# Decays, running sums and exponentials of a segment scan in PSUM, with the decays spread over their columns by the scalar engine

## The chip, the core and the metric

The kernel runs on one core of a Trainium2 chip. The metric is the device time of one execution in microseconds (us). The engines are PE (TensorE), DVE (VectorE), ACT (ScalarE), POOL (GpSimd) and SP (SyncE, which only issues transfers here).

## What is computed

A block of a network on x of 32 images, 64 channels, 48 x 48 pixels (73,728 tokens of 64 values). First a per-image product of pixels with pixels, then a graph attention over 262,144 edges plus one self loop per token, whose output gates four small networks:

```python
x = x + conv(_ln_c(x))              # per image: s = relu(xn^T xn)**2, out = s applied to Wc x + bc
t = tokens(x);  y = _ln_t(t)
h = (y @ W_gat).reshape(M, 4, 4)    # M = 73728, 4 heads of 4 values
e = leaky_relu(a_src[src] + a_dst[dst], 0.2)          # one per edge and head
ee = exp(e - segment_max(e, dst)[dst])
denom = segment_sum(ee, dst)
agg = segment_sum(h[src] * (ee / denom[dst]), dst) + b_gat
scores = layernorm(agg).mean over heads;  w = softmax(top 2 of 4)
t = t + sum_e gate_e * (gelu(y @ W1[e] + b1[e]) @ W2[e] + b2[e])
```

The change lies in the segment maximum and the segment sums.

## The kernel before, in words

The program runs through four stages. It sorts the edges by destination. It then computes the 32 images, and for each stores a table of 24 values per token in memory (16 values of h, 4 source and 4 destination scores). Then comes the segment stage, and last the stage that combines the four networks, image by image.

The sorted list of 335,872 edges and loops is cut into 8 groups of 128 rows (partitions) of W = 328 entries, and each row into 4 pieces of CW = 82. So there are 32 chunks, k = 0 to 31, four per group.

POOL gathers the table's rows for a chunk with 82 indirect transfers (L1080), each of 128 rows of 24 values, and has at most four of them under way. When 10 gathers of the next chunk are out it stores the gathered chunk to memory (L1087). A group's gathers wait until the table holds the images that the group needs (L1091). The last group, chunks 28 to 31 with 328 gathers, needs the last image.

SP loads a stored chunk into the tile got (L975, two buffers), and stores it back when DVE has put the results into it (L980).

DVE begins with chunk 0 only when the image stage is over (L1607), and takes the chunks one behind the other in one order, L1659 to L1692. For each chunk it forms the scores (L1671 to L1675), runs a scan for the running maximum MF of each segment (L1676), and forms two exponents in X: that of the decay, which scales the running sum when the maximum rises or a segment starts, and that of the entry (L1678 to L1680). ACT takes both exponentials in one instruction into FX (L1433), while DVE waits (L1681). DVE then copies the decay of each of 4 heads to 5 columns of G0 (L1682), copies the entry's weight into the fifth column of G1 (L1683), multiplies the four values of each head by it into G1's other columns (L1685, four times), and runs the scan of 20 columns (L1688): S = G0 * previous S + G1. The result goes to got with its axes turned (L1690), and the maximum after it (L1691). A chunk's last sums are carried into the next chunk's first column of G1 (L1665).

After chunk 31 the rows' tails are joined (L1693 to L1736) and POOL gathers the segments' results for the last stage (L1133). In the image stage DVE squares tiles at L1584 while POOL gathers for the groups 0 to 6. In the last stage DVE forms hg (L1823) and res (L1813), each from one input in PSUM and one in SBUF, and carry is copied from PSUM at L1723.

Of the kernel before, what the change touches and what calls it, by code (L numbers as in the profile page):

```python
# [13 lines left out]
F32 = mybir.dt.float32  # L14
# [4 lines left out]
ALU = mybir.AluOpType  # L19
ACT = mybir.ActivationFunctionType  # L20
AX = mybir.AxisListType

P = 128
# [14 lines left out]
def kernel_program(nc, x, Wc, bc, Wg, att_s, att_d, b_gat, gamma, beta, W1, b1, W2, b2, edges, out):  # L38
# [25 lines left out]
    with ExitStack() as ctx:  # L64
        def sb(name, shape, dt=F32):
            return ctx.enter_context(nc.sbuf_tensor(name, shape, dt))
        n.last = sb("last", [P, 1])
        n.lasti = sb("lasti", [P, 1], I32)
        n.ident = sb("ident", [P, P])
        n.need = sb("need", [1, n.G], I32)  # L70
        sort_edges(nc, n, edges)
        flow(nc, n, Wc, bc, Wg, att_s, att_d, b_gat, gamma, beta, W1, b1, W2, b2)
# [494 lines left out]
def flow(nc, n, Wc, bc, Wg, att_s, att_d, b_gat, gamma, beta, W1, b1, W2, b2):  # L567
    B, C, NP, HE, NH, NX = n.B, n.C, n.NP, n.HE, n.NH, n.NX
# [17 lines left out]
    NC5 = NH * (NX + 1)  # L586
    G, W, CW = n.G, n.W, n.CW
# [14 lines left out]
    with ExitStack() as ctx, ExitStack() as early, ExitStack() as late:  # L602
# [3 lines left out]
        def sem(name):  # L606
            return ctx.enter_context(nc.semaphore(name))
# [7 lines left out]
        def ph(name, shape, dt=F32):  # L615
            return late.enter_context(nc.sbuf_tensor(name, shape, dt))
# [74 lines left out]
        D1 = ph("D1", [P, NH, CW + 1])  # L691
        MF = ph("MF", [P, NH, CW + 1])
        X = ph("X", [P, 2, NH, CW])
        FX = ph("FX", [P, 2, NH, CW])
        G0 = ph("G0", [P, NH, NX + 1, CW + 1])
        G1 = ph("G1", [P, NH, NX + 1, CW + 1])
        S = ph("S", [P, NH, NX + 1, CW + 1])
        tails = ph("tails", [P, 3, G, NC5])
        first = ph("firstend", [P, G])
        heads_st = ph("heads_st", [P, G])  # L700
# [106 lines left out]
        vq = sem("vq")  # L807
        v_exp = sem("v_exp")
        a_exp = sem("a_exp")
        v_rows = sem("v_rows")  # L810
        seg_out = [sem("seg_out0"), sem("seg_out1")]
        v_tails = sem("v_tails")
# [506 lines left out]
        def _(act):  # L1319
# [110 lines left out]
            act.wait_ge(img_done, 1)  # L1430
            with act.Fori(0, NK) as k:
                act.wait_ge(v_exp, k + 1)
                act.activation(FX[:, :, :, :].rearrange("p a h j -> p (a h j)"), X[:, :, :, :].rearrange("p a h j -> p (a h j)"), ACT.Exp).then_inc(a_exp, 1)  # L1433
            for k in range(3):
                act.wait_ge(pe_tails, k + 1)
                act.activation(rt[:, k, :], turn_ps[:, k, :], ACT.Copy).then_inc(a_tails, 1)
# [40 lines left out]
        def _(dve):  # L1477
# [135 lines left out]
            def set_up(ins):  # L1613

                done[0] += 1
                ins.then_inc(v_set, 1)
                dve.wait_ge(v_set, done[0])
# [14 lines left out]
            dve.memset(MF[:, :, CW:CW + 1], NEG)  # L1632
            dve.memset(G0[:, :, :, 0:1], 0.0)
            dve.memset(Mo[:, 0:1], NEG)
            dve.memset(So[:, 0:1], 0.0)
            set_up(dve.memset(S[:, :, :, CW:CW + 1], 0.0))
            dve.wait_ge(c_rdy, 3)
# [5 lines left out]
            with dve.Fori(0, G // 2) as it:  # L1643
                for par in range(2):
                    q = it * 2 + par
                    cnt = [0]

                    def link(ins):

                        cnt[0] += 1  # L1650
                        ins.then_inc(vq, 1)
                        dve.wait_ge(vq, q * (NL * KCH + GL) + cnt[0])
                    one = lambda t: t[:, bass.ds(q, 1)]
                    dve.wait_ge(g_in[par], 32 * (it + 1))
                    for c in range(KCH):
                        k = q * KCH + c
                        st = stg[:, par, c * CW:(c + 1) * CW].unsqueeze(1).to_broadcast([P, NH, CW])
                        if c == 0:
                            dve.memset(D1[:, :, 0:1], NEG)  # L1659
                            dve.memset(G1[:, :, :, 0:1], 0.0)  # L1660
                            dve.wait_ge(ad_rdy, q + 1)
                            dve.tensor_copy(A1[:, :, 0:1].rearrange("p h a -> p a h"), adh[:, bass.ds(q, 1), HE + NH:HE + 2 * NH])
                        else:
                            dve.tensor_copy(D1[:, :, 0:1], MF[:, :, CW:CW + 1])
                            dve.tensor_copy(G1[:, :, :, 0:1], S[:, :, :, CW:CW + 1])  # L1665
                            dve.tensor_copy(A1[:, :, 0:1], AD[:, :, CW:CW + 1])
                        dve.tensor_scalar(D0[:, :, 1:CW + 1], st, NEG, None, ALU.mult)
                        dve.tensor_scalar(A0[:, :, 1:CW + 1], st, -1.0, 1.0, ALU.mult, ALU.add)
                        dve.wait_ge(got_in[c % 2], q * (8 * KCH) + (c // 2 + 1) * 16)
                        r = got[:, c % 2, :, :]  # L1670
                        link(dve.tensor_tensor(A1[:, :, 1:CW + 1], r[:, :, HE + NH:HE + 2 * NH].rearrange("p j h -> p h j"), st, ALU.mult))  # L1671
                        link(dve.tensor_tensor_scan(AD[:, :, :].rearrange("p h j -> p (h j)"), A0[:, :, :].rearrange("p h j -> p (h j)"),
                                                    A1[:, :, :].rearrange("p h j -> p (h j)"), 0.0, ALU.mult, ALU.add))
                        link(dve.tensor_tensor(ee[:, :, :], r[:, :, HE:HE + NH].rearrange("p j h -> p h j"), AD[:, :, 1:CW + 1], ALU.add))
                        link(dve.scalar_tensor_tensor(D1[:, :, 1:CW + 1], ee[:, :, :], 0.2, ee[:, :, :], ALU.mult, ALU.max))  # L1675
                        link(dve.tensor_tensor_scan(MF[:, :, :].rearrange("p h j -> p (h j)"), D0[:, :, :].rearrange("p h j -> p (h j)"),  # L1676
                                                    D1[:, :, :].rearrange("p h j -> p (h j)"), NEG, ALU.add, ALU.max))
                        link(dve.tensor_tensor(X[:, 0, :, :], MF[:, :, 0:CW], D0[:, :, 1:CW + 1], ALU.add))  # L1678
                        link(dve.tensor_tensor(X[:, 0, :, :], X[:, 0, :, :], MF[:, :, 1:CW + 1], ALU.subtract))
                        dve.tensor_tensor(X[:, 1, :, :], D1[:, :, 1:CW + 1], MF[:, :, 1:CW + 1], ALU.subtract).then_inc(v_exp, 1)  # L1680
                        dve.wait_ge(a_exp, k + 1)  # L1681
                        dve.tensor_copy(G0[:, :, :, 1:CW + 1], FX[:, 0, :, :].unsqueeze(2).to_broadcast([P, NH, NX + 1, CW]))  # L1682
                        dve.tensor_copy(G1[:, :, NX, 1:CW + 1], FX[:, 1, :, :])  # L1683
                        for h in range(NH):
                            last = dve.tensor_tensor(G1[:, h, 0:NX, 1:CW + 1], r[:, :, h * NX:(h + 1) * NX].rearrange("p j e -> p e j"),  # L1685
                                                     FX[:, 1, h, :].unsqueeze(1).to_broadcast([P, NX, CW]), ALU.mult)
                        link(last)
                        link(dve.tensor_tensor_scan(S[:, :, :, :].rearrange("p h e j -> p (h e j)"), G0[:, :, :, :].rearrange("p h e j -> p (h e j)"),  # L1688
                                                    G1[:, :, :, :].rearrange("p h e j -> p (h e j)"), 0.0, ALU.mult, ALU.add))
                        dve.tensor_copy(r[:, :, 0:NC5], S[:, :, :, :].rearrange("p h e j -> p (h e) j")[:, :, 1:CW + 1].rearrange("p c j -> p j c"))  # L1690
                        dve.tensor_copy(r[:, :, NC5:RW], MF[:, :, 1:CW + 1].rearrange("p h j -> p j h")).then_inc(v_rows, 1)  # L1691
                        dve.wait_ge(v_rows, k + 1)  # L1692
                    dve.tensor_copy(tails[:, 0, bass.ds(q, 1), :].rearrange("p a c -> p (a c)"), S[:, :, :, CW:CW + 1].rearrange("p h e a -> p (h e a)"))  # L1693
                    dve.tensor_copy(tails[:, 1, bass.ds(q, 1), :].rearrange("p a (h e) -> p (a h) e", e=NX + 1),
                                    MF[:, :, CW:CW + 1].to_broadcast([P, NH, NX + 1]))
                    dve.tensor_copy(one(heads_st), stg[:, par, 0:1])
                    dve.tensor_reduce(one(any_st), stg[:, par, :], AX.X, ALU.max)
                    link(dve.tensor_scalar(far[:, :], endg[:, par, :], -FAR, FAR, ALU.mult, ALU.add))
                    link(dve.tensor_tensor(far[:, :], far[:, :], offs[:, :], ALU.add))
                    link(dve.tensor_reduce(one(first), far[:, :], AX.X, ALU.min))  # L1700
                    dve.sem_inc(g_free, 1)
                    assert cnt[0] == NL * KCH + GL, cnt
# [149 lines left out]
```

## Time and profile before

| what | us |
|---|---|
| median of 3 runs (9629.45 to 9663.77) | 9639.11 |
| the profiled execution | 9653.17 |
| its span, first to last instruction | 9651.3 |
| DVE busy | 4179.5 |
| POOL busy | 3393.6 |
| PE busy | 4358.1 |

No engine is busy for half of the span, since the stages have different limits. The span must therefore be read by stage: sorting to about 1280 us, images to about 7320, segments to about 7985, and the rest. A row of the timeline gives the start in us from the span's start, the duration in us, engine, line, operation and tiles, and in brackets how long the engine was idle before it and what ended that. A row of groups gives busy time in us and the mean of one in ns behind the first bar.

### The profile page before, as it was taken

How to read it: one execution, taken by the hardware profiler on the slowest of the kernel's cores; microseconds unless marked ns; L12 is line 12 of the kernel's file. 1: busy time of each engine (PE TensorE's matmuls, PEld its weight loads, DVE VectorE, ACT ScalarE, POOL GpSimd, SP SyncE). 2: the span in 40 equal slices, each digit the busy share in tenths (PEclk: the TensorE clock that was granted, in tenths of full speed). 3: DMA queues.
4: the chain of work that ended last, by engine and by line, in shares of the span. 5: the costliest groups of instructions: out<-in, count | busy, mean ns of one | idle time of the engine just before them, and what ended most of it. 6: DMA issues, size and time to landing. Idle time of an engine off the chain costs nothing.

```text
span 9651.3 us, 67440 instructions
## 1 busy us (share of the span) xinstructions
PE 4358.1 (45%) x19408; PEld 1405.3 (15%) x19408; DVE 4179.5 (43%) x4795; ACT 2870.2 (30%) x3766; POOL 3393.6 (35%) x3444
## 2 busy tenths in 40 slices
PE   0011039991111111111169318999992003776777
PEld 0011013330000000000023102333331001111112
DVE  8999965550000000000035104555557973444445
ACT  0000057770000000000047206777772101333333
POOL 2000000007667666667620660000005874333331
PEclk9855569995555555555589659999996555666668
DMA  0000001111111111111111110010112331111112
GB/s 38 0 0 0 13 20 30 28 31 18 20 22 18 21 17 19 22 17 25 17 22 28 25 20 27 26 31 27 31 30 91 129 105 29 44 44 44 37 44 47
DMA packets 287256, 303.47 MB, mean 31 GB/s; under 512 B 178301, under 2 KB 242024, under 8 KB 286184
## 3 DMA queue, kind: packets, MB, share of 16 engines
q1 hardware_dynamic: 145848, 226.51, 7.7%
q0 software_dynamic: 107840, 72.05, 5.6%
q10 hardware_dynamic: 33280, 1.18, 0.2%
q8 instruction: 167, 2.74, 0.1%
q14 instruction: 121, 0.99, 0.0%
HBM read 139.76 MB, written 140.87 MB: 29 GB/s over the span
## 4 chain that ended last, share of the span: by engine, by line
another core or an unknown queue 33%; PE 32%; issue 9%; POOL 5%; DVE 4%; ACT 3%; DMA 1%; DVEq 0%; ACTq 0%; SPq 0%; POOLq 0%
PE acc L1209 11%; PE gram L1228 6%; POOL rows L1080 5%; PE gram L1229 5%; PE up L1301 3%; PE eacc L1289 3%; PE gb L1309 2%; ACT rel L1396 1%; PE misc L1156 1%; PE misc L1183 1%; DVE hg L1823 1%; ACT hid L1464 1%; PE misc L1195 0%; DVE tk L1528 0%
## 5 line engine op out<-in xcount | busy, mean ns | idle before, releaser
L1080 POOL DMA_INDIRECT rows<-htab_d,cidx x2624 | 2713.8, 1034 | 1065.4 <-issue 896.4
L1584 DVE TENSOR_TENSOR s<-rel 128x1024 f32<-128x1024 f32 (+1 forms) x960 | 1071.0, 1118 | 4189.6 <-issue 2606.3
L1396 ACT ACTIVATE rel<-gram 128x1024 f32<-128x1024 f32 (+1 forms) x1440 | 1344.2, 939 | 3692.4 <-remote 2696.3
L1228 PE MATMUL gram<-hl 128*128 128x512 f16 (+1 forms) x2880 | 1087.1, 382 | 1906.1 <-issue 1642.6
L1209 PE MATMUL acc<-s,gT 128*64 128x512 f32 (+1 forms) x5760 | 1567.2, 609 | 120.3 <-issue 120.3
L1229 PE MATMUL gram<-hl,lh 128*128 128x512 f16 (+1 forms) x2880 | 1077.4, 379 | 0.2 <-issue 0.2
L1093 POOL DMA_INDIRECT adh<-htab_d,heads x8 | 7.7, 962 | 2767.1 <-DMA htab_d<-hx 2763.7
L1823 DVE TENSOR_TENSOR hg<-gb,hid 128x768 f32<-128x768 f32 x384 | 367.4, 957 | 837.8 <-ACT hid L1464 561.3
L1228 PEld LDWEIGHTS gram<-hl 128*128 128x128 f16 x2880 | 289.1, 100 | 2962.0 <-issue 2427.4
L1464 ACT ACTIVATE hid<-up,b1t 128x768 f32<-128x768 f32 x384 | 342.9, 900 | 1049.9 <-PE up L1301 580.3
L1133 POOL DMA_INDIRECT R<-seg_d,nidx x576 | 548.3, 952 | 191.9 <-issue 168.2
L241 PE MATMUL turned<-ident,edges 128*128 128x128 f32 x544 | 100.5, 367 | 1006.9 <-DVEq L358 1006.9
L1301 PE MATMUL up<-tne,w 64*128 64x384 f32 x1536 | 484.5, 718 | 0.6 <-DVEq L1724 0.6
L1309 PE MATMUL gb<-ge,pick 8*128 8x384 f16 x768 | 247.9, 412 | 516.4 <-DVE hg L1823 333.9
L1401 ACT ACTIVATE s<-rel 128x1024 f32<-128x1024 f32 (+1 forms) x480 | 466.4, 972 | 20.1
L1045 POOL MEMSET mean<- 64x64 f32 x1 | 0.1, 144 | 1273.1 <-POOLq L90 1273.1
L1289 PE MATMUL eacc<-hg,w 128*64 128x384 f32 x1536 | 442.9, 665 | 0.8 <-DVE hg L1823 0.8
L308 DVE TENSOR_TENSOR edges<-edges 128x2048 f32<-128x2048 f32 (+1 forms) x204 | 412.0, 2020 | 34.9 <-ACT edges L259 27.6
L1209 PEld LDWEIGHTS acc<-s,gT 128*64 128x64 f32 x5760 | 306.6, 141 | 740.4 <-issue 706.6
L309 DVE TENSOR_TENSOR edges<-edges 128x2048 f32<-128x2048 f32 (+1 forms) x204 | 410.6, 2013 | 0.0
L259 ACT ACTIVATE edges<-turned 128x1024 f32<-128x1024 f32 x68 | 67.9, 1024 | 935.8 <-PE turned L241 935.6
L1229 PEld LDWEIGHTS gram<-hl,lh 128*128 128x128 f16 x2880 | 292.6, 102 | 158.3 <-issue 29.2
(330 smaller groups left out, 3910.1 us busy)
## 6 DMA issues: line engine op xcount, KB each, us to landing
rows<-htab_d,cidx POOLq DMA_INDIRECT x2624
raw_d<-rows POOLq DMA_DIRECT2D x32, 984.0 KB
got<-raw_d SPq DMA_DIRECT2D x32, 984.0 KB
seg_d<-got SPq DMA_DIRECT2D x32, 984.0 KB, 3.9
lh<-hl SPq DMA_DIRECT2D x64, 288.0 KB
x_d<-x SPq DMA_DIRECT2D x32, 576.0 KB
tn_d<-tf SPq DMA_DIRECT2D x32, 576.0 KB
tne<-tn_d SPq DMA_DIRECT2D x32, 576.0 KB
```

Of the source, the lines that this page charges most:

```text
L1080: pool.indirect_dma_start(out=rows[:, c % 2, j, :], out_offset=None, in_=n.htab, in_offset=bass.IndirectOffsetOnAxis(ap=cidx[:, c % 2, j:j ...
L1133: pool.indirect_dma_start(out=R[:, par, j, :], out_offset=None, in_=n.seg, in_offset=bass.IndirectOffsetOnAxis(ap=nidx[:, par, j:j + 1], a ...
L1209: last = pe.matmul(acc[(par + c) % 2][j * C:(j + 1) * C, 0:w], gT[:, par, 2 * k + j, :], s2[:, u % SLOTS, j * w:(j + 1) * w], start=k == 0 ...
L1228: pe.matmul(bank[:, j, 0:w], hl[:, par, pixels], hl[:, par, o:o + w], start=True, stop=False)
L1229: last = pe.matmul(bank[:, j, 0:w], lh[:, par, pixels], hl[:, par, o:o + w], start=False, stop=True)
L1289: last = pe.matmul(bank[h * C:(h + 1) * C, 0:EW], w2[:, k, :], hg[:, (i + 0) % 2, h, :], start=False, stop=k == NX - 1)
L1301: last = pe.matmul(up[i % 2][:, h, 0:EW], w1[rows_, k, :], tne[rows_, par, cp * EW:(cp + 1) * EW], start=True, stop=True)
L1309: last = pe.matmul(gb[:, h, 0:EW], pick[:, k, :], g[0:2 * NX, par, o:o + EW], start=True, stop=True)
L1396: act.activation(rel[:, t % RELS, 0:2 * w].rearrange("p (j x) -> p j x", j=2), gram[(par + t) % 2][:, :, 0:w], ACT.Relu, scale=1.0 / SPLIT ...
L1401: act.activation(s2[:, t % SLOTS, 0:2 * w], rel[:, t % RELS, 0:2 * w], ACT.Square).then_inc(a_s2, 1)
L1584: dve.tensor_tensor(s2[:, t % SLOTS, 0:2 * w], rel[:, t % RELS, 0:2 * w], rel[:, t % RELS, 0:2 * w], ALU.mult).then_inc(v_s2, 1)
L1823: dve.tensor_tensor(hg[:, i % 2, :, :], gb[:, :, 0:EW], hid[:, i % 2, :, :], ALU.mult).then_inc(v_hg, 1)
```

## The change

FX, G0 and S move from SBUF into one PSUM tile of 2 x 2048 values per partition, sumsP: G0 in its first half, S in the second, and behind S the 328 values of FX, which now holds the entry's weight alone. ACT writes the decays' exponentials straight into G0, spread over the five columns of each head, in an instruction of its own behind the one for FX. DVE's copy of the decays is left out, and DVE waits for the new semaphore a_decay ahead of the scan. G1, X, MF and got stay in SBUF.

```diff
-        FX = ph("FX", [P, 2, NH, CW])
-        G0 = ph("G0", [P, NH, NX + 1, CW + 1])
         G1 = ph("G1", [P, NH, NX + 1, CW + 1])
-        S = ph("S", [P, NH, NX + 1, CW + 1])
+        with ExitStack() as summing:
+            sums_ps = summing.enter_context(nc.psum_tensor("sumsP", [P, 2, 2048], F32))
+        scan_of = lambda k: sums_ps[:, k, 0:NC5 * (CW + 1)].rearrange("p (h e j) -> p h e j", h=NH, e=NX + 1)
+        G0, S = scan_of(0), scan_of(1)
+        FX = sums_ps[:, 1, 1664:1664 + NH * CW].rearrange("p (h j) -> p h j", h=NH)
...
+        a_decay = sem("a_decay")
...
-                act.activation(FX[:, :, :, :].rearrange("p a h j -> p (a h j)"), X[:, :, :, :].rearrange("p a h j -> p (a h j)"), ACT.Exp).then_inc(a_exp, 1)
+                act.activation(FX, X[:, 1, :, :], ACT.Exp).then_inc(a_exp, 1)
+                act.activation(G0[:, :, :, 1:CW + 1], X[:, 0, :, :].unsqueeze(2).to_broadcast([P, NH, NX + 1, CW]), ACT.Exp).then_inc(a_decay, 1)
...
                         dve.wait_ge(a_exp, k + 1)
-                        dve.tensor_copy(G0[:, :, :, 1:CW + 1], FX[:, 0, :, :].unsqueeze(2).to_broadcast([P, NH, NX + 1, CW]))
-                        dve.tensor_copy(G1[:, :, NX, 1:CW + 1], FX[:, 1, :, :])
+                        dve.tensor_copy(G1[:, :, NX, 1:CW + 1], FX)
                         for h in range(NH):
                             last = dve.tensor_tensor(G1[:, h, 0:NX, 1:CW + 1], r[:, :, h * NX:(h + 1) * NX].rearrange("p j e -> p e j"),
-                                                     FX[:, 1, h, :].unsqueeze(1).to_broadcast([P, NX, CW]), ALU.mult)
+                                                     FX[:, h, :].unsqueeze(1).to_broadcast([P, NX, CW]), ALU.mult)
                         link(last)
-                        link(dve.tensor_tensor_scan(S[:, :, :, :].rearrange("p h e j -> p (h e j)"), G0[:, :, :, :].rearrange("p h e j -> p (h e j)"),
+                        dve.wait_ge(a_decay, k + 1)
+                        link(dve.tensor_tensor_scan(sums_ps[:, 1, 0:NC5 * (CW + 1)], sums_ps[:, 0, 0:NC5 * (CW + 1)],
                                                     G1[:, :, :, :].rearrange("p h e j -> p (h e j)"), 0.0, ALU.mult, ALU.add))
-                        dve.tensor_copy(r[:, :, 0:NC5], S[:, :, :, :].rearrange("p h e j -> p (h e) j")[:, :, 1:CW + 1].rearrange("p c j -> p j c"))
+                        dve.tensor_copy(r[:, :, 0:NC5], S.rearrange("p h e j -> p (h e) j")[:, :, 1:CW + 1].rearrange("p c j -> p j c"))
```

On DVE, in the second chunk of the loop's body before the change, from the last exponent to the next chunk's first row (vq is the chain of DVE's own steps, a_exp tells of the exponentials):

```order
L1680 TENSOR_TENSOR X<-D,MF 128x328 [waits vq]
L1681 REGISTER_ALU
L1682 COPY G<-FX 128x20x82 [waits a_exp]
L1683 COPY G<-FX 128x4x82
L1685 TENSOR_TENSOR G<-got,FX 128x4x82 x4
L1652 REGISTER_ALU
L1688 SCALAR_TENSOR_TENSOR S<-G 128x1660 [waits vq]
L1652 REGISTER_ALU
L1690 COPY got<-S 128x82x20 [waits vq]
L1691 COPY got<-MF 128x82x4
```

And the same place after it, where line numbers are four higher and G0, S and FX all read sumsP:

```order
L1684 TENSOR_TENSOR X<-D,MF 128x328 [waits vq]
L1685 REGISTER_ALU
L1686 COPY G<-sumsP 128x4x82 [waits a_exp]
L1688 TENSOR_TENSOR G<-got,sumsP 128x4x82 x4
L1656 REGISTER_ALU
L1692 SCALAR_TENSOR_TENSOR sumsP<-sumsP,G 128x1660 [waits a_decay,vq]
L1656 REGISTER_ALU
L1694 COPY got<-sumsP 128x82x20 [waits vq]
L1695 COPY got<-MF 128x82x4
```

The copy of 20 x 82 decays is gone from DVE, and the wait for the decays stands five instructions further on, at the scan.

On ACT, the loop over the chunks before the change:

```order
L1431 UNCONDITIONAL_BRANCH [waits img_done]
L1431 ISA
L1433 ACT_TABLE_LOAD
L1433 ACTIVATE FX<-X 128x656 [waits v_exp]
L1431 REGISTER_ALU
L1431 COMPARE_AND_BRANCH
```

And after it:

```order
L1434 UNCONDITIONAL_BRANCH [waits img_done]
L1434 ISA
L1436 ACT_TABLE_LOAD
L1436 ACTIVATE sumsP<-X 128x328 [waits v_exp]
L1437 ACTIVATE sumsP<-X 128x20x82
L1434 REGISTER_ALU
L1434 COMPARE_AND_BRANCH
```

One exponential of 656 values per partition became one of 328 and, behind it, one that writes 1640.

## Rows read from the trace of the kernel before

**Rows 1.** The page, 40 slices of the span, busy tenths of two engines.
```profile
DVE  8999965550000000000035104555557973444445
...
POOL 2000000007667666667620660000005874333331
```
**Rows 2.** Busy time by stretch, the segment stage: busy us (instructions) of each engine.
```profile
7320.00:7985.00 665.00, 5.16 (x25) 3.33 (x25) 562.16 (x791) 67.06 (x66) 524.70 (x340) 0.50 0.37 119
```
**Rows 3.** Chain that ended last, 7336 to 7960 us: shares by engine and line.
```profile
by line: POOL rows L1080 77.1%; issue 16.2%; DMA rows<-htab_d,cidx 4.8%; DMA got<-raw_d 1.0%; DMA raw_d<-rows 0.7%; POOL raw_d L1087 0.3%; POOL cidx L1099 0.2%; DVE A L1671 0.2%; POOLq L1086 0.0%; SPq L974 0.0%
```
**Rows 4.** Timeline, the end of the segment stage.
```profile
7914.46 0.32 DVE L1668 TENSOR_SCALAR A<-stg 128x328 f32<-128x328 f32 x1
...
7946.48 0.94 POOL L1080 DMA_INDIRECT rows<-htab_d,cidx  x1 [0.30 <-issue]
...
7959.80 0.95 DVE L1671 TENSOR_TENSOR A<-got,stg 128x328 f32<-128x328 f32 x1 [45.02 <-DMA got<-raw_d]
...
7976.57 0.43 DVE L1691 COPY got<-MF 128x328 f32<-128x328 f32 x1
```
**Rows 5.** Gathers of L1080 by stretch: length, busy us (count), clock, DMA.
```profile
7336.00:7914.50 578.50, 482.46 (x291) 0.50 0.37 121
...
7919.00:7947.50 28.50, 21.71 (x23) 0.50 0.14 10
```
**Rows 6.** Timeline, DVE and POOL, one chunk's end and the next one's sums.
```profile
7348.40 3.62 DVE L1688 TENSOR_TENSOR_SCAN S<-G 128x1660 f32<-128x1660 f32 x1
7348.54 5.43 POOL L1080 DMA_INDIRECT rows<-htab_d,cidx  x1 [0.30 <-issue]
7352.05 1.80 DVE L1690 COPY got<-S 128x1640 f32<-128x1640 f32 x1
...
7361.56 1.24 POOL L1080 DMA_INDIRECT rows<-htab_d,cidx  x1 [0.30 <-issue]
...
7361.67 1.01 DVE L1682 COPY G<-FX 128x1640 f32<-128x1640 f32 x1 [0.81 <-ACT FX L1433]
7362.60 0.33 DVE L1683 COPY G<-FX 128x328 f32<-128x328 f32 x1
7362.86 3.52 DVE L1685 TENSOR_TENSOR G<-got,FX 128x328 f32<-128x328 f32 x4
7363.11 1.41 POOL L1080 DMA_INDIRECT rows<-htab_d,cidx  x1 [0.30 <-issue]
```
**Rows 7.** Timeline, image stage: a gather beside a product of two SBUF inputs.
```profile
2410.24 1.22 DVE L1584 TENSOR_TENSOR s<-rel 128x1024 f32<-128x1024 f32 x1 [34.02 <-issue]
...
2410.34 1.94 POOL L1080 DMA_INDIRECT rows<-htab_d,cidx  x1 [0.30 <-issue]
```
**Rows 8.** Timeline, last stage: a gather beside a product with one PSUM input.
```profile
8066.36 0.96 DVE L1823 TENSOR_TENSOR hg<-gb,hid 128x768 f32<-128x768 f32 x1
8066.48 0.94 POOL L1133 DMA_INDIRECT R<-seg_d,nidx  x1 [0.30 <-issue]
```
**Rows 9.** Groups by form, 7320 to 8010 us: costs near those of the changed instructions.
```profile
L1674 DVE TENSOR_TENSOR ee<-got,AD 128x328 f32<-128x328 f32 x32 | 30.5, 955 | 1.1
...
L1433 ACT ACTIVATE FX<-X 128x656 f32<-128x656 f32 x32 | 24.0, 749 | 579.2 <-DVE X L1680 579.2
L1679 DVE TENSOR_TENSOR X<-X,MF 128x328 f32<-128x328 f32 x32 | 16.0, 500 | 1.1
...
L1438 ACT ACTIVATE ea<-ex 20x2048 f32<-20x2048 f32 x1 | 1.9, 1908 | 6.1 <-DVE ex L1718 6.1
...
L1723 DVE COPY carry<-carryT 128x320 f32<-128x320 f32 x1 | 0.5, 493 | 2.0 <-PE carryT L1270 2.0
```
**Rows 10.** Groups by form, whole span: instructions with an input in PSUM.
```profile
L1823 DVE TENSOR_TENSOR hg<-gb,hid 128x768 f32<-128x768 f32 x384 | 367.4, 957 | 837.8 <-ACT hid L1464 561.3 <-remote 185.4 <-issue 63.8
...
L1813 DVE TENSOR_TENSOR res<-eacc,x2e 128x384 f32<-128x384 f32 x96 | 52.5, 547 | 1.0 <-PE eacc L1289 1.0
...
L1365 ACT ACTIVATE c<-misc 128x352 f32<-128x352 f32 x128 | 51.7, 458 | 6.0 <-PE misc L1183 6.0
```

## The prediction

> **What bounds the kernel now.** I read the page's slices first: POOL gathers beside an almost idle DVE for much of the image stage, and then both are busy together for a short time, at tenths 5 to 8 in slices 30 to 32 [rows 1]. That is the segment stage, the only one that the change touches. In its 665 us DVE is busy for 562 and POOL for 525, PE and ACT hardly at all [rows 2]. So it is one of these two, and busy time doesn't say which; the chain of waits does: from 7336 to 7960 us the gathers of L1080 take 77% of it, and "issue", the gaps between the gathers, most of the rest [rows 3]. DVE, though busier, is not on the chain.
>
> The end of the stage shows why [rows 4]. DVE has finished chunks 0 to 30 and the first steps of chunk 31 at 7914.46 + 0.32 = 7914.8. It then sits idle for 45.0 us, because POOL issues the last gather only at 7946.48, and it takes to 7959.80 until that has landed, been stored and loaded again. From the last gather's end (7947.4) to that point it is 12.4 us, and chunk 31 then takes to 7976.57 + 0.43 = 7977.0.
>
> Why is POOL late? While DVE works, 291 gathers take 578.5 us, 1.99 us each; once DVE is idle, 23 take 28.5 us, 1.24 us each [rows 5]. The 328 gathers of the last group would be out in about 407 us if DVE let them. The timeline of one chunk shows which instructions hold them up [rows 6]. A gather that starts 0.14 us into the scan L1688 takes 5.43 us instead of 0.94: it ends 0.12 us after the copy L1690. Beside L1685 a gather takes 1.41, and there are two such per chunk; beside the copy L1682 it takes 1.24. That is 4.49 + 2 x 0.47 + 0.30 = 5.73 us per chunk.
>
> What these instructions have in common shows elsewhere. In the image stage a gather 0.10 us into a product of two SBUF inputs takes 1.94 us and ends with it plus 0.82 us [rows 7]. In the last stage a gather at the same place in a product with one PSUM input takes 0.94 us, as if alone [rows 8]. So for products and scans it is not DVE being busy that holds POOL, but the second input in SBUF. The copies L1682 and L1690 hold it with a single SBUF input; what a copy out of PSUM does, no row shows.
>
> **The change, part by part.** Two clocks run: DVE's, which must take 32 chunks in a row, and POOL's, which must issue 328 gathers. The stage ends with the later.
>
> *POOL.* After the change the scan and the products have one SBUF input each (G1, got) and one in PSUM, the form of rows 8. The copy that follows the scan reads PSUM, and L1682 is gone. If all four let go, POOL gets back 5.73 us in each of the 31 chunks that DVE takes while it gathers, 178 us: the last gather ends at 7947.4 - 178 = 7769, and chunk 31 is loaded 12.4 us later, at 7782. The short products and scans from L1671 to L1680 keep two SBUF inputs and go on costing POOL what they cost now. If the copy to got goes on holding for its 1.80 us, POOL gets back 31 x 1.80 = 56 us less and delivers at 7838; if it gets back only half of the 178, at 7871.
>
> *DVE, per chunk.* (a) L1682 goes: it runs from 7361.67 to the next start at 7362.60 [rows 6], -0.93 us. (b) DVE waits for one exponential of 328 values instead of 656: 749 ns now [rows 9], and the row of 352 values, from PSUM, takes 458 [rows 10], so -0.29. (c) The copy of 328 weights to G1 reads PSUM: 0.33 us now [rows 6], while the one copy of the trace out of PSUM takes 493 ns for 320 values [rows 9]: +0.16. (d) The products L1685 stay at 0.88 us from one to the next. They may gain: products of 328 values take 955 ns where one input is got with its steps of 24 values, 500 where both run straight [rows 9], so the bounds are -4 x 0.44 = -1.8 and a small loss. I take 0, since got stays where it is and as it is read. (e) The scan takes 3.62 us. No row shows one with PSUM on either side. Products with a PSUM input take (957 - 547) / 384 = 1.07 ns per value [rows 10], the scan 3617 / 1660 = 2.18, so it has time for one read and one write of that price per value, and I take 0. Upper bound: a further 1.07 for the read and 1.07 for the write of each value, 1660 x 2.14 = +3.55. Lower bound: the products' rate, 1660 x 1.07 = 1.8 us, -1.8. (f) The copy to got, 1640 values at 1.07 from the 547 ns row of 384, takes 1.89 instead of 1.80: +0.10. Its upper bound is rival A. Together -0.93 - 0.29 + 0.16 + 0.10 = -0.96 us.
>
> *ACT.* The new exponential writes 1640 values; 2048 take 1908 ns [rows 9], which bounds it from above. It begins when that for FX ends, when DVE goes on with the weights' copy and four products, 0.4 + 4 x 0.88 = 3.9 us, so the wait for a_decay costs nothing as long as these take over 1.9. Behind the waiting scan stand the copies to got, and SP's store waits for those. ACT has nothing else to do here (67 us busy of 665 [rows 2]), and its table load moves behind the new exponential, where nobody waits.
>
> *Sum.* DVE is ready for chunk 31 at 7914.8 - 31 x 0.96 = 7885, when POOL has long delivered it (7782, or 7871 by half). DVE takes over as the bound. The stage ends at 7885 + (7977.0 - 7959.8) - 0.96 = 7901.3 instead of 7977.0: **75.7 us** less, of which 45.0 is DVE's idle time and 30.7 its saved work. No more than that can come from POOL, however much it gains. All behind it, the joining of the tails and the last stage, begins that much sooner and is not changed. The profiled execution of 9653.2 us becomes 9577.5. It is 14.1 us over the median of 9639.1; against the median I get 9563.4, say **9563 us**, -0.8%.
>
> **The rivals.**
>
> *A. The turned read of the sums out of PSUM is slow (within 0.3%).* L1690 reads S across, one value of each of 20 columns, 83 values apart. For this no PSUM row exists. In SBUF a product whose input steps by 24 values pays (955 - 500) / 328 = 1.39 ns per value more [rows 9]. At that price the copy costs 1640 x 1.39 = 2.28 us more per chunk, 73 us in 32: DVE gives back what it gained, and the sum is -2.7, 9636 us. For it: DVE is then the bound, so every added us counts 32 times. Against it: in SBUF the same copy takes 1.10 ns per value (1800 / 1640), hardly more than a straight product. The Trainium skill ("Advanced Engine Details and Errata", Memory Cachelines) says that PSUM lines hold two fp32 values, and that every two consecutive elements should be contiguous for the best throughput; this reading never is, so by that rule this rival holds. No run shown here has such a read.
>
> *B. The scan is slower in PSUM (slower).* DVE is the bound after the change, so a dearer scan goes straight to the end. At the upper bound of (e), +3.55 us x 32 = 113.6, the sum is +38 us: 9677. It decides from 75.7 / 32 = 2.4 us per chunk on, and is slower by over 0.3% from 3.3. For it: no scan with PSUM is in the trace, and this one reads and writes there. Against it: products with a PSUM input run at the straight rate, and the scan at half of it.
>
> *C. POOL is not let go (within 0.3%).* If a scan or a product holds POOL whatever its inputs' place, only L1682's 0.30 x 31 = 9.3 us and chunk 31's 0.96 come in: 10 us, 9629. If only the scan with its copy goes on holding, the products' 0.94 comes too: (0.94 + 0.30) x 31 + 1 = 39 us, 9600, faster. Against it: rows 7 and 8 differ in little but the input's place. The Trainium skill ("SBUF — State Buffer", Who interferes with whom) has it that a DVE instruction with at most one SBUF input, outside the two-port modes, does not contend with GpSimd; a product's 0.94 us [rows 8] agrees, and no row here shows it for a scan.
>
> *D. The products get quicker as well (faster).* If the 955 against 500 ns comes from two SBUF inputs at once and not from the steps alone, the four products drop by 0.44 us each, 1.76 x 32 = 56 us more: -132, 9507. POOL's 7782 still comes before DVE's 7831.
>
> **How the numbers follow.** Forecast 0.50, A 0.20, B 0.10, C 0.10 (0.06 for 9629, 0.04 for 9600), D 0.10. The likeliest is 9563. Its own range, with (c) to (f) off by 0.6 us per chunk together, is 9544 to 9582. To hold 8 in 10 the range takes in A and C, and leaves B and D out: rounded outwards, 9540 to 9640. A measurement of this kernel can tell some 0.3%, 29 us, from no change. Faster: forecast, D and C's second case, 0.50 + 0.10 + 0.04 = 0.64. Same: A and C's first, 0.26. Slower: B, 0.10.
>
> **What would show it.** Right: the gathers beside the scan at 0.94 us; their mean beside DVE near 1.0 to 1.1 us instead of 482.46 / 291 = 1.66 [rows 5]; POOL done some 100 us before DVE begins its last chunk, so no 45 us wait at the first product of chunk 31; DVE's period down by about 1 us; the wait for FX near 0.5 us and none at the scan for the decays. The chain through the stage runs over DVE's lines instead of L1080. A shows in the copy to got at over 3 us, B in the scan at over 5, C in gathers that still last over 4 us beside the scan, D in products near 0.5 us. The forecast fails if DVE's chunk gets longer instead of shorter, by whichever instruction: with POOL out of the way nothing hides that any more.

## The result, and the profile after

| kernel | median us | lowest to highest | runs |
|---|---|---|---|
| before, on the same chip | 9635.09 | 9620.11 to 9667.82 | 10 |
| changed | 9751.44 | 9726.95 to 9770.77 | 9 |

The ratio is 1.0117, with a 95% interval of 1.0101 to 1.0133: slower by 1.2%, where 9563 and faster was forecast. The profiled execution took 9752.1 us, its span is 9750.3, against 9651.3 before.

The page's slices of the changed kernel, DVE and POOL, answer to [rows 1]. In slices 30 to 32 POOL is now done after two slices; beside it DVE stands at 5 tenths, and only in the third, when POOL is done, at 9:

```profile
DVE  8999965540000000000045015555555593444445
...
POOL 2000000017666666766610750000007504333331
```

Busy time of the segment stage by engine (PE, PEld, DVE, ACT, POOL; then PE's clock, DMA share, GB/s), after, beside [rows 2]. DVE's busy time is about what it was (550 us), but chunk 31 ends at 8064 us in place of 7977 (this stretch goes on to 8093, some 20 us further behind that end than the one of before):

```profile
7320.00:8093.00 773.00, 9.06 (x45) 5.71 (x45) 550.28 (x773) 105.95 (x100) 331.16 (x342) 0.50 0.32 102
```

The chain of waits after, from 7336 to 8060 us, beside [rows 3]. POOL's gathers, 77.1% before, are gone from its head. DVE's lines follow, but a third is "issue" and "another core or an unknown queue", time in which the profile sees no work that is waited for:

```profile
by line: issue 20.8%; DVE G L1688 12.7%; another core or an unknown queue 11.7%; DVE sumsP L1692 10.6%; DVE got L1694 8.0%; DVE AD L1676 5.2%; DVE ee L1678 4.5%; DVE A L1675 3.7%; DVE MF L1680 3.6%; DVE X L1682 3.2%; DVE X L1683 3.1%; DVE D
```

Where is that time? Two chunks of one kernel show it. DVE's timeline in chunk 1 (start, duration, line; in brackets the idle time before and what ended it) beside [rows 6]:

```profile
7352.39 0.50 DVE L1684 TENSOR_TENSOR X<-D,MF 128x328 f32<-128x328 f32 x1
7353.40 0.50 DVE L1686 COPY G<-sumsP 128x328 f32<-128x328 f32 x1 [0.51 <-ACT sumsP L1436]
7353.82 3.53 DVE L1688 TENSOR_TENSOR G<-got,sumsP 128x328 f32<-128x328 f32 x4
7357.38 3.62 DVE L1692 TENSOR_TENSOR_SCAN sumsP<-sumsP,G 128x1660 f32<-128x1660 f32 x1
7361.04 1.87 DVE L1694 COPY got<-sumsP 128x1640 f32<-128x1640 f32 x1
```

POOL beside it. Where [rows 6] has a gather of 5.43 us beside scan and copy, these take 0.94 and start every 1.25 us:

```profile
7357.34 0.94 POOL L1083 DMA_INDIRECT rows<-htab_d,cidx  x1 [0.30 <-issue]
7358.59 0.94 POOL L1083 DMA_INDIRECT rows<-htab_d,cidx  x1 [0.30 <-issue]
7359.84 0.95 POOL L1083 DMA_INDIRECT rows<-htab_d,cidx  x1 [0.30 <-issue]
```

And chunk 4, 60 us on, the same instructions with the same durations:

```profile
7410.57 0.95 DVE L1675 TENSOR_TENSOR A<-got,stg 128x328 f32<-128x328 f32 x1
7418.72 0.85 DVE L1676 TENSOR_TENSOR_SCAN AD<-A 128x332 f32<-128x332 f32 x1 [7.20 <-remote]
7420.12 0.96 DVE L1678 TENSOR_TENSOR ee<-got,AD 128x328 f32<-128x328 f32 x1 [0.55 <-DVE AD L1676]
7421.52 0.50 DVE L1679 SCALAR_TENSOR_TENSOR D<-ee 128x328 f32<-128x328 f32 x1 [0.44 <-DVE ee L1678]
7422.92 0.85 DVE L1680 TENSOR_TENSOR_SCAN MF<-D 128x332 f32<-128x332 f32 x1 [0.90 <-issue]
...
7425.73 0.50 DVE L1683 TENSOR_TENSOR X<-X,MF 128x328 f32<-128x328 f32 x1 [0.90 <-DVE X L1682]
7427.13 0.50 DVE L1684 TENSOR_TENSOR X<-D,MF 128x328 f32<-128x328 f32 x1 [0.90 <-DVE X L1683]
...
7435.52 3.62 DVE L1692 TENSOR_TENSOR_SCAN sumsP<-sumsP,G 128x1660 f32<-128x1660 f32 x1 [2.57 <-remote]
```

Each step behind L1675 waits only for DVE's own step before it (the last scan also for ACT, done 5 us earlier). That step is over; its completion signal comes late. ("remote" stands for a wait whose end the profile can put down to no work.) The scan L1676 starts 7.20 us after its producer ended, and then the steps start 1.40 us apart, however long they are: 0.50 or 0.96 us. The trace also keeps when a semaphore was raised: that of chunk 4's L1675 at 7418.70, 7.18 us behind the instruction's end and 0.02 us ahead of the scan's start. In chunks 16 to 31, and in every chunk of the kernel before, the same signal comes 0.01 us after the end. So the signal is late, and not the step that waits for it. The four products L1688, which wait for nothing between them, take 3.53 us as ever.

By the starts of L1675, chunks 0 to 2 and 16 to 30 take 16.95 us (some 20 at a group's end). Chunks 3 to 15, from 7381 to 7786, take 28.6 to 38.2 each, 405 us in place of some 231: +174. Against that stand 45 us of idle time that are gone and 1.06 us less in each of 32 chunks, 79 us together: DVE's chunks take 734.4 us in place of 640.0, 94 us more. The spans differ by 99 (9750.3 - 9651.3), as DVE began 7 us sooner and the rest took 12 us longer.

POOL gathers from 7314.3 to 7754.4, every 1.25 us from the first, but DVE's first late step comes at 7386.5, in chunk 3. And chunk 15, whose steps begin when the last gather has ended, still has late ones, until 7772:

```profile
7755.04 0.95 DVE L1675 TENSOR_TENSOR A<-got,stg 128x328 f32<-128x328 f32 x1
7761.03 0.85 DVE L1676 TENSOR_TENSOR_SCAN AD<-A 128x332 f32<-128x332 f32 x1 [5.04 <-remote]
...
7770.12 0.50 DVE L1684 TENSOR_TENSOR X<-D,MF 128x328 f32<-128x328 f32 x1 [0.90 <-DVE X L1683]
```

Some 72 us to begin and 18 to end look like a backlog that fast gathers fill and that then drains. Whether it is one, and of what, no run shows.

The same signs stand in the trace of before. Beside the gathers of groups 0 to 5 an image takes up to 1250 us, and 91 to 96 where none run. Busy time of three stretches, before, in the columns of [rows 2]: without gathers, with them, without:

```profile
1600.00:2100.00 500.00, 478.12 (x2447) 156.63 (x2443) 274.26 (x314) 356.39 (x505) 0.00 (x0) 0.99 0.10 28
2200.00:3000.00 800.00, 117.05 (x298) 30.02 (x296) 32.84 (x39) 41.41 (x54) 551.34 (x587) 0.53 0.13 20
5900.00:6400.00 500.00, 478.96 (x2481) 158.92 (x2481) 268.58 (x309) 355.40 (x505) 0.00 (x0) 0.99 0.11 30
```

298 matmuls in 800 us, against 2447 in 500. The waits of the whole span, before (total us, times, longest), name no work either:

```profile
ACT rel L1396 <- remote: 2696.3, 107, 66.9
DVE s L1584 <- issue: 2606.3, 72, 88.3
```

### The profile page after: what moved, and what is told of

It reads as the page before. It is cut to its first block, busy times and chain, and to the rows that moved or that the text cites. A ratio compares the mean times of both kernels' runs of the same rounds, so it can differ in the third digit from the quotient of the medians.

```text
span 9750.3 us, 67472 instructions
## 1 busy us (share of the span) xinstructions
PE 4383.8 (45%) x19408; PEld 1408.6 (14%) x19408; DVE 4156.9 (43%) x4763; ACT 2907.1 (30%) x3798; POOL 3197.0 (33%) x3444
## 4 chain that ended last, share of the span: by engine, by line
another core or an unknown queue 34%; PE 32%; DVE 9%; issue 8%; ACT 3%; DVEq 0%; POOL 0%; ACTq 0%; DMA 0%; SPq 0%; POOLq 0%
PE acc L1212 10%; PE gram L1231 6%; PE gram L1232 5%; PE up L1304 3%; PE eacc L1292 3%; PE gb L1312 2%; ACT rel L1399 1%; DVE G L1688 1%; PE misc L1159 1%; PE misc L1186 1%; DVE sumsP L1692 1%; DVE hg L1827 1%; ACT hid L1468 1%; DVE got L1694 1%
## 5 line engine op out<-in xcount | busy, mean ns | idle before, releaser
L1083 POOL DMA_INDIRECT rows<-htab_d,cidx x2624 | 2513.9, 958 | 1079.3 <-issue 888.5
```

Source lines behind the costliest of these rows:

```text
L1083: pool.indirect_dma_start(out=rows[:, c % 2, j, :], out_offset=None, in_=n.htab, in_offset=bass.IndirectOffsetOnAxis(ap=cidx[:, c % 2, j:j ...
```

## The experiments

**Theory T.** Gathers that start at POOL's full rate make the completion signals of the other engines late. Before, DVE's scans, copies and products held POOL in the segment stage, and that kept the rate down (1.91 us from start to start in the last group; 1.34 after the change). **Rivals.** R1: ACT's second instruction with its new semaphore makes the steps late. R2: the scan and products on PSUM do.

| kernel | median us | ratio to before, 95% interval |
|---|---|---|
| e1_wait | 10139.81 | 1.0518 (1.0495 to 1.0542) |
| e2_memset | 9576.47 | 0.9925 (0.9897 to 0.9953) |
| e3_scan_sbuf | 9567.99 | 0.9925 (0.9904 to 0.9947) |
| e8_scan_psum | 9760.62 | 1.0113 (1.0075 to 1.0152) |
| e7_narrow, one run | 9734.16 | before 9637.49 |
| e4_before_paced | 8439.87 | 0.8757 (0.8735 to 0.8778) |
| e5_two_in_flight | 7967.13 | 0.8258 (0.8233 to 0.8284) |
| e6_paces, one run | 8003.69 | before 9637.49 |
| e11_before_two | 8088.11 | 0.8416 (0.8387 to 0.8445) |
| e9_last_stage | 7488.09 | 0.7770 (0.7748 to 0.7792) |
| e10_switch | 7794.62 | 0.8105 (0.8071 to 0.8140) |
| e12_best | 7428.66 | 0.7699 (0.7681 to 0.7717) |

### Slower gathers in the last group alone

e1_wait:

```diff
                         pool.wait_ge(landed[t % IN_FLIGHT], 16 * (t // IN_FLIGHT))
+                    if g == G - 1:
+                        pool.wait_ge(landed[(t - 1) % IN_FLIGHT], 16 * ((t - 1) // IN_FLIGHT + 1))
```

> The changed kernel, but in the last group each gather also waits until the one ahead of it has landed, so that one starts about every 2.1 us in place of 1.25 us. Theory T (gathers let go at their full rate make the completion signals of the other engines late): no chunk of the segment stage has late steps, the stage is bound by GpSimd at 328 x 2.1 = 690 us, last gather at about 7314 + 690 = 8004, end 1704 us behind it as before: about 9710 us. Rivals R1 (the second ScalarE instruction with its new semaphore makes the steps late) and R2 (the scan and products on PSUM do): the chunks stay at 28 us or more though the gathers are slow, about 24 of them while gathers run: 9800 us or above.

Measured 10139.81. Chunks 0 to 27 take 16.9 to 20.2 us without one late step, so R1 and R2 fall: both are still in this kernel. The time was missed because a gather that waits for the one before takes 3.41 us on average ((8438.0 - 7320.2) / 328), not 2.1, and POOL becomes the bound by far.

e2_memset:

```diff
+                    if g == G - 1:
+                        if t > (G - 1) * KCH * CW:
+                            pool.wait_ge(spaced, t - (G - 1) * KCH * CW)
+                        pool.memset(spare[:, :], 0.0).then_inc(spaced, 1)
```

> The changed kernel, with one memset of 128x420 on GpSimd behind each gather of the last group (about 0.45 us, by the 128x1152 one at 1.06 us), so that a gather starts about every 1.7 us; nothing waits for a landing that did not before. T: chunks at 17 to 18 us throughout, last gather at 7314 + 328 x 1.7 = 7872, end 1704 us behind it: about 9575 us, faster than both. R1 and R2: chunks stay at 28 us or more while gathers run (19 of them in place of 13, 12 us each): about 9820 us.

Measured 9576.47. A gather starts every 1.66 us on average. Timelines of DVE and of POOL at the same place as chunk 4 above:

```profile
7411.70 0.50 DVE L1688 TENSOR_TENSOR X<-MF,D 128x328 f32<-128x328 f32 x1
7412.23 0.55 DVE L1689 TENSOR_TENSOR X<-X,MF 128x328 f32<-128x328 f32 x1
7412.81 0.50 DVE L1690 TENSOR_TENSOR X<-D,MF 128x328 f32<-128x328 f32 x1
```

```profile
7410.64 0.98 POOL L1085 DMA_INDIRECT rows<-htab_d,cidx  x1 [0.17 <-issue]
7411.61 0.47 POOL L1090 MEMSET spare<- 128x420 f32 x1
7412.25 0.95 POOL L1085 DMA_INDIRECT rows<-htab_d,cidx  x1 [0.17 <-issue]
```

DVE's steps start 0.53 to 0.58 us apart, in place of 1.40. While gathers run all chunks take 17.1 to 17.8 us, with those at a group's end 20.3 to 21.1. POOL has more work here than in the changed kernel, and the program is 175 us faster.

### The parts of the change

e3_scan_sbuf puts G0 and S back in SBUF:

```diff
+        G0 = ph("G0", [P, NH, NX + 1, CW + 1])
+        S = ph("S", [P, NH, NX + 1, CW + 1])
-        G0, S = scan_of(0), scan_of(1)
```

> The changed kernel with the decays and the running sums back in SBUF; the exponentials stay in PSUM and ScalarE still spreads the decays with its second instruction and the new semaphore. T: the scan and the copy hold GpSimd again (4.49 of the 5.73 us a chunk are not given back), GpSimd needs about 18.4 us a chunk, few or no late steps, last gather near 7905: about 9605 us. R2 (the PSUM operands of the scan make the steps late) says the same. R1 (second instruction and semaphore): chunks stay near 29 us while gathers run: about 9750 us or above.

Measured 9567.99: no late step, chunks at 16.95 us, gathers 1.72 us apart. The profiled execution took 9550.3, 55 less than expected: its last group began 28 us sooner than in the trace of before, and its gathers took 563 us in place of some 584 (7905 - 7321). From one start to the next the median is 1.25 us, full rate; but beside scan and copy, once a chunk, a gather takes 4.36 us in place of 0.94. ACT's second instruction costs nothing (R1 falls again).

e8_scan_psum is the reverse, before with only these two in PSUM:

```diff
-        G0 = ph("G0", [P, NH, NX + 1, CW + 1])
-        S = ph("S", [P, NH, NX + 1, CW + 1])
+        G0, S = scan_of(0), scan_of(1)
```

> The kernel before with the decays and the running sums alone in PSUM; the exponentials stay in SBUF and VectorE still spreads the decays. GpSimd gets back 4.49 us a chunk (scan and copy); the products and one subtraction still hold it 1.24 us a chunk, so the mean period of the last group's gathers would be 1.343 + 1.24 / 10.25 = 1.46 us in place of the 1.34 us of the changed kernel. T: if 1.46 us is slow enough, no late steps, VectorE bounds at about 18.0 us a chunk: 9595 us; if it isn't, chunks of 28 us and more again while gathers run: 9750 us or above. R1 (second ScalarE instruction with its semaphore), which this kernel hasn't: 9595 us. R2 (the scan on PSUM makes the steps late): 9750 us or above.

Measured 9760.62: chunks 5 to 15 take 29.4 to 40.6 us while gathers run, the others 18.85 to 22. The gathers came 1.346 us apart, not 1.46: in a chunk of 30 us DVE holds POOL no longer than in one of 18, so late steps raise the rate of the gathers further. So of the parts of the change it is the scan's and copy's letting go of POOL that starts it. T and R2 say the same here; e1 and e2 had told them apart.

e7_narrow moves a quarter of the bytes in the last group, and leaves out the right values of that group:

```diff
-                    pool.indirect_dma_start(out=rows[:, c % 2, j, :], out_offset=None, in_=n.htab,
+                    wide = RW if g < G - 1 else RW // 4
+                    pool.indirect_dma_start(out=rows[:, c % 2, j, 0:wide], out_offset=None, in_=n.htab.rearrange("m (a c) -> (m a) c", c=wide),
```

> The changed kernel; in the last group each gather moves a quarter of each row (6 of 24 numbers, from other rows, so that this group's share of the result is not computed), with as many gathers, rows and waits. If the bytes that the gathers move make the steps late: chunks near 17 us throughout, about 9575 us. T (the rate at which gathers are issued): chunks 3 to 15 stay at 28 to 38 us, about 9750 us.

Measured 9734.16, with chunks 3 to 15 at 28.6 to 38.9 us. DVE's timeline, chunk 4:

```profile
7396.34 0.85 DVE L1677 TENSOR_TENSOR_SCAN AD<-A 128x332 f32<-128x332 f32 x1 [7.20 <-issue]
7397.74 0.95 DVE L1679 TENSOR_TENSOR ee<-got,AD 128x328 f32<-128x328 f32 x1 [0.55 <-DVE AD L1677]
7399.14 0.50 DVE L1680 SCALAR_TENSOR_TENSOR D<-ee 128x328 f32<-128x328 f32 x1 [0.45 <-DVE ee L1679]
```

The same 7.20 us, the same 1.40: it isn't the bytes. (Gathers, rows and rate stay the same here.)

### The image stage, and how slow is slow enough

e4_before_paced adds to the kernel before, after every gather:

```diff
+                    if t > 0:
+                        pool.wait_ge(spaced, t - 0)
+                    pool.memset(spare[:, :], 0.0).then_inc(spaced, 1)
```

> The kernel before, with one memset of 128x420 on GpSimd behind every gather of all eight groups, so that those beside the image stage start about every 1.75 us in place of 1.34 us. T, taken as general (gathers at full rate also make the image stage's steps late, where images take 500 to 1250 us in place of 93): images take about 93 us throughout, GpSimd bounds from its first group on: 2157 + 2624 x 1.75 = 6750, and some 1700 us behind it: about 8450 us. If the long images have another cause, or if 1.75 us is still too fast: image stage as before and the last group slower by 0.45 x 328 = 150 us: 9640 to 9790 us.

Measured 8439.87, with the images at 91 to 96 us throughout. The stretch that had 298 matmuls before:

```profile
2200.00:3000.00 800.00, 764.77 (x3931) 252.27 (x3928) 433.23 (x495) 567.97 (x803) 723.13 (x923) 0.99 0.20 43
```

DVE starts chunk 0 at 4386 in place of 7337 us; the program gains only 1200 of these 2950, because POOL's gathers, 1.66 to 1.84 us each, now set the end.

e5_two_in_flight needs no added instruction:

```diff
-    IN_FLIGHT = 4
+    IN_FLIGHT = 2
```

> The changed kernel with two gathers in flight in place of four (one number), in all groups. One gather in flight went at 3.4 us a gather, so two go at about 1.7 us, with no instruction added. T (the rate of the gathers is the cause): images 93 us and chunks 17 us throughout, GpSimd bounds from its first group on: 2157 + 2624 x 1.7 = 6618 and some 1700 us behind it: about 8320 us, faster than the kernel before by 13 to 14%. If the memset itself did the good in the paced kernels and not the lower rate: images long as before, 9600 to 9750 us.

Measured 7967.13, 353 us less than expected: the usual step, the median from one gather's start to the next, is 1.32 to 1.42 us by group (1.43 to 1.69 on average), not 1.7. Images take up to 117 us, so a few signals are late at this rate.

e6_paces looks for the limit:

```diff
+    SPACE = [300, 200, 150, 100, 50, 420, 420, 420]
+                    pool.memset(spare[:, 0:SPACE[g]], 0.0).then_inc(spaced, 1)
```

> The changed kernel with a memset behind each gather whose width goes by the group: 300, 200, 150, 100, 50, 420, 420, 420 columns. A step of 0.33 us for 420 columns makes the usual period 1.47, 1.39, 1.34, 1.30, 1.25 us and 1.58 us for the last three. T says that an image beside a group slower than some limit takes 93 us and beside a faster one several hundred; it does not say where the limit is. If all five are slow enough: 2157 + 328 x (1.55 + 1.48 + 1.44 + 1.40 + 1.36 + 3 x 1.67) = 6172, and 1700 us behind it: about 7870 us. If none of the five is: about 9600 us.

Busy time by group, groups 0 to 5, one line each, in the columns above (the first pair is PE's time and matmuls):

```profile
2157.00:2702.00 545.00, 507.22 (x2591) 166.21 (x2589) 286.61 (x326) 375.41 (x529) 489.91 (x661) 0.99 0.19 40
2705.00:3229.00 524.00, 482.02 (x2451) 158.07 (x2450) 270.82 (x307) 354.72 (x504) 468.97 (x662) 0.99 0.21 44
3231.00:3715.00 484.00, 327.58 (x1441) 103.28 (x1441) 156.75 (x178) 205.80 (x290) 427.00 (x662) 0.81 0.17 35
3718.00:4182.00 464.00, 168.99 (x527) 45.06 (x527) 66.41 (x76) 80.47 (x114) 393.08 (x662) 0.60 0.13 23
4184.00:4651.00 467.00, 185.59 (x661) 53.76 (x661) 68.85 (x79) 93.61 (x126) 382.68 (x663) 0.64 0.14 27
4653.00:5230.00 577.00, 537.72 (x2754) 177.71 (x2754) 305.31 (x348) 401.84 (x568) 521.95 (x662) 0.97 0.19 42
```

Measured 8003.69, between the two that were expected. The usual steps were 1.48, 1.40, 1.35, 1.31, 1.27 and 1.58 us, near the forecast of them; the means, with DVE's holds and other pauses in them, 1.66, 1.60, 1.48, 1.42, 1.42 and 1.76. Matmuls per us: 4.8, 4.7, 3.0, 1.1, 1.4, 4.8; without gathers 4.9. In this one execution the rate of other work breaks between usual steps of 1.40 and 1.31 us. That isn't a limit for every kernel: in e3_scan_sbuf a usual step of 1.25 does no harm, where pauses make a mean of 1.72. The mean fits both better, but it falls, too, when DVE's steps are late, so it is cause and effect at once. PE's granted clock falls with its work, from 0.99 to 0.60, near the lower of its levels (1.2 of 2.4 GHz).

### What the change is worth once gathers are slower, and the last stage

e11_before_two is the kernel before with IN_FLIGHT = 2.

> The kernel before with two gathers in flight in place of four, to see what the change is worth once the gathers go slower; beside the changed kernel with two in flight (7967 us). T: images about 93 to 115 us as there. VectorE again holds GpSimd 5.73 us in each chunk of the segment stage: 19 chunks beside the fifth group (109 us) and 12 beside the next three (69 us), of which the gathers' own waits for a landing take up a part: 7967 + 100 to 178, about 8110 us. If the change were at fault for itself and not by letting the gathers go: below 7967 us.

Measured 8088.11, 121 us above the changed kernel with the same number, which ran on another chip. The last gather ends at 6400.5 in place of 6251.9 us, 149 us later, inside the expected 100 to 178. So the change as such is worth 1.5%, or 1.9% by the two ratios to before; what lost time was the rate that it allowed.

e9_last_stage paces the 576 gathers of the last stage too:

```diff
-            with pool.Fori(0, B // 2) as it:
+            for it in range(B // 2):
...
+                        if k or j:
+                            pool.wait_ge(spaced, k * TW + j)
+                        pool.memset(spare[:, :], 0.0).then_inc(spaced, 1)
```

> The changed kernel with two gathers in flight, and a memset of 128x300 behind each of the 576 gathers of the last stage too (its loop over 32 pairs written out, so that waits are on constants): they start every 1.48 us or so in place of 1.25 us. In that stage a pair takes 50 us, of which the chain of waits shows a piece of about 14 us as 'another core or an unknown queue' beside each burst of 18 gathers. T: these pieces are late signals and go: 31 x 14 = 430 us less than with two in flight alone, about 7530 us. Rival: they are something else, and the slower gathers only cost: 7967 to 8080 us.

Measured 7488.09, 479 us less. The last stage by engine, with two in flight alone:

```profile
6290.00:7964.00 1674.00, 1139.40 (x4048) 307.27 (x4048) 750.82 (x1454) 526.44 (x577) 574.55 (x622) 0.68 0.18 40
```

and with this stage paced:

```profile
6300.00:7508.00 1208.00, 963.06 (x4062) 274.04 (x4060) 761.54 (x1454) 531.56 (x580) 800.55 (x1200) 0.84 0.26 57
```

The same 1454 steps of DVE in 1208 us in place of 1674, 226 us of POOL's time added. One row of the waits, 6600 to 7600 us, with two in flight alone, has no counterpart in the paced one:

```profile
ACT hid L1468 <- remote: 286.2, 32, 14.1
```

ACT waits there for PE's product up, which is over by then: the one that ended at 6908.77 lets ACT go on at 6923.20, 14.4 us later. POOL's loop is written out here too, and no run does that alone; but the waits that go are of ACT for PE, which have no part in that loop.

e10_switch holds only the groups beside images to two in flight, by a second wait:

```diff
+                    if 2 <= t and g < 5:
+                        pool.wait_ge(landed[(t - 2) % IN_FLIGHT], 16 * ((t - 2) // IN_FLIGHT + 1))
```

> As the kernel with the last stage paced, but only the first five groups, those beside the image stage, have two gathers in flight; the last three have four. T: in those three GpSimd goes at 1.343 us a gather in place of 1.43 to 1.46 us (95 us less in all); VectorE's steps there come late again, but it waits about 100 us a chunk for GpSimd and hides that: about 95 us below the kernel with the last stage paced, near 7435 us. If late steps cost there too: equal to that kernel or above it.

Measured 7794.62, a miss. The last three groups took 1367 us with the pauses between them in place of 1415, 48 us less where 95 were expected. From the last gather to the end it was 1229 us in place of 1242, so late steps there cost nothing. But the usual step of the first four groups was 1.83 to 1.84 us, though the condition is that of two in flight (1.41).

e12_best gives each gather one wait again:

```diff
+                    lands = early_in if g < PACED else landed
+                    n_in = len(lands)
+                    if t >= n_in:
+                        pool.wait_ge(lands[t % n_in], 16 * (t // n_in))
```

> The kernel with two gathers in flight and the last stage paced, but the last three groups, which lie beside no image, have four in flight. Here each gather has one wait (two semaphores of their own for the first five groups), since a second wait ahead of each gather was what cost 0.4 us a gather in the kernel that switched with an added wait. First five groups at 1.40 us usual period, last three at 1.34 to 1.40 us in place of 1.43 to 1.45 us, that is 48 us less by the gathers of that kernel (1367 us for the three groups in place of 1415); VectorE's late steps there hide under its waits for GpSimd of about 100 us a chunk: about 7440 us. If they cost, or if the second wait was not the cause: equal to 7488 us or above it.

Measured 7428.66, near the 7440 expected, ratio 0.7699: 23% below the kernel before, 24% below the changed one. The first groups' usual step is 1.37 to 1.41 us again, so the second wait was the cost, as far as these two kernels show; why it costs 0.4 us wasn't tried.

## Why the prediction was wrong

Most terms of the sum came out. *POOL* lets go: gathers beside the scan take 0.94 us, the last one ends at 7754.4 (forecast 7769; the group also began 7 us sooner). The Trainium skill's rule on at most one SBUF input ("SBUF — State Buffer", Who interferes with whom), which the prediction could not show for a scan, holds for it. *DVE's chunk*, where undisturbed, is 16.95 us in place of 18.01, -1.06 (forecast -0.96): wait for FX 0.51 (0.81 - 0.29 = 0.52), copy from FX 0.50 (0.49), products as before, scan 3.62 (unchanged), copy to got 1.87 (1.89). *ACT* spreads the decays in 1.52 us, and in undisturbed chunks nobody waits for them. The bound did pass to DVE, and chunk 31 doesn't wait for its rows.

So rivals A to D all fell. A's copy costs 1.14 ns a value, though it reads one value of each column; the Trainium skill's advice on pairs in a line ("Advanced Engine Details and Errata", Memory Cachelines) doesn't show in its time. B's scan isn't slower, C's gathers are free, D's products don't gain.

**The step that failed** is in the sum: "DVE is ready for chunk 31 at 7914.8 - 31 x 0.96 = 7885", with the sentence that no more can come from POOL "however much it gains". It took DVE's steps to be untouched by what POOL does once it is let go. They are not: at full rate 13 chunks lose 174 us, more than twice the 75.7 won, and DVE comes to chunk 31 at 8048. The forecast's value and its path are what e2 gives, where the only thing added is a slower POOL: 9576, with DVE as the bound and no wait at chunk 31. e3's 9568 is as near by luck: POOL is the bound there, chunk 31 waits 13.8 us for its rows, and the last group began early. The rivals priced a dearer instruction, and none a POOL that is too fast.

The rows to see it were there. [rows 1] has DVE near 0 tenths in slices 9 to 19 where POOL gathers at tenths 6 and 7; the prediction called DVE "almost idle" there and didn't ask why. [rows 7] was read for its 1.94 us, and has in its bracket a wait of 34.02 us ended by "issue". And the last group before, in which DVE's steps were in time, was the only one that DVE held to 1.91 us a gather. The hold that the change removes was priced as a cost alone; it was also what kept POOL slow enough.

## What to carry to other kernels

Before an engine is let go, look for a stretch of the same trace in which it already runs free, and see what the others do there: waits on "issue" or "remote" with nothing late behind them are a finding, not noise. Trains of indirect gathers should have their rate set on purpose, by how many are in flight or by other work between them, and the rate tried in small steps. A wait removed from a busy engine may be the brake that the rest of the program runs on.

## What the runs showed that was not expected

Completion signals can come late by far more than the work they report: DVE's next step 1.40 us after the last one's start where the work takes 0.50, in the image stage waits of ACT of 25 us each (2696.3 / 107) and of DVE of 36 (2606.3 / 72), matmuls from 4.9 per us down to 0.4 (298 / 800). The step from little harm to much is short: in e6 a usual step of 1.40 us does little, and 1.31 takes three quarters of the other engines' work. Pauses count as well: with one of 3.4 us once a chunk (4.36 - 0.94) and shorter ones, e3 bears gathers at full rate between them. The lateness comes some 72 us behind the first gather and outlives the last by 18. A quarter of the bytes changes nothing. What in the chip holds the signals back is not shown; gathers of fewer rows at the same rate, which would part instructions from row requests, weren't tried. Every time here is of an execution whose spans were recorded, so no run tells whether that recording has a part in it. The Trainium skill ("VectorE: DVE Perf Modes", The TRN2 errata) warns that on-completion semaphore increments at a high rate from one engine can deadlock another, and advises spacing them out. Nothing deadlocks here, and spacing the gathers did cure the delay; that such increments are the cause no run shows.
